# w2 counted first and turned ternary during attention, x loaded in one go, on 8 cores

## The chip, the cores and the metric

The kernel runs on the 8 cores of one Trainium2 chip, with one launch. Each core computes 1,024 rows of the output (half of the query rows of one of four sequences) and there is no communication between cores. The metric is the device time of the slowest core, in microseconds (us), as the median over executions. A profiled execution on the slowest core gives the rows that are read below. Engines: PE is TensorE, ACT is ScalarE, DVE is VectorE, POOL is GpSimd, SP is the engine whose queue here only issues DMAs.

## What is computed

One transformer layer, cut to what matters: grouped-query causal attention, a residual and a layer norm, a gated feed-forward network whose three weight matrices are first turned ternary, again a residual and a layer norm.

```python
def ternary_quant(w):
    s = jnp.mean(jnp.abs(w))
    return jnp.clip(jnp.round(w / s), -1.0, 1.0) * s      # for w1, w3, w2, each as a whole

# x: (4, 2048, 2048); 16 query heads, 4 key/value heads, head size 128; hidden size 5461
q, k, v = x@Wq + bq, x@Wk + bk, x@Wv + bv
attn = softmax(where(causal, -inf, q@k.T / sqrt(128)))
x = layernorm(x + attn @ v)
x = layernorm(x + (silu(x@w1q.T) * (x@w3q.T)) @ w2q.T)
return x
```

The scale s needs the whole of a weight matrix before a single weight can be made ternary. So each core reads w1, w3 and w2 (about 45 MB each in f32) twice: once for the sum of absolute values, once to use them.

## The kernel before

Each engine has its own program, and waits on semaphores are written by hand: `W(engine, name, value)` waits, `INC` counts up. Everything a core holds lies in two big tensors, `ab` (bf16, columns A_...) and `af` (f32, columns F_...), whose areas are reused from stage to stage. `on(engine, fn)` appends fn to an engine's program, so that the order of these calls is the order in which the engine works.

**Projections (L156 to L292).** POOL loads x transposed, casting f32 to bf16 on the way: 16 pieces of 128x1024 (half of the sequence), then wk and wv. PE makes K for 4 groups (32 matmuls each) and V for 8 tiles (16 matmuls each). When that is done (`pm` 12) POOL loads the second half over the first (L198) and PE does the same again. After `pm` 24 POOL loads the query rows (L259) and then one piece of wq for each head (L264); PE makes Q for 16 heads (32 matmuls each, L279). DVE evacuates each unit.

**Sums of absolute values (L297 to L343).** Beside this, SP loads the weights in pieces through two buffers (L324): w1 and w3 in 15 pieces each of up to three chunks (128x6144 f32, 3 MB; the last of each one chunk), w2 in 16 pieces of 128x5504. ACT takes the absolute value of each piece and accumulates (L335). ACT waits for the piece after the one that it works on; SP loads piece i when ACT has done piece i-2. The 30 pieces of w1 and w3 stand in ACT's program ahead of attention. The 16 pieces of w2 stand inside it, one for each head, behind step kc = 7.

**Attention (L345 to L441).** 16 heads of 16 steps (kc). At each step PE makes scores (L356) into psA or psB in turn, ACT takes the exponential (L407), DVE multiplies the diagonal block by a mask (L429), and PE adds the denominator (L375) and the output (L382). In PE's program the scores of a step stand ahead of the denominator and output of the step before; these wait for the mask (`mk`), the scores for the exponential of the step before (`ex`). At a head's end ACT copies the output out (L411).

**Scales and layer norm (L443 to L600)**, then **FFN A (L626 to L733):** for each of 43 chunks SP loads 1 MB of w1 and of w3, DVE makes them ternary (L670, L673), PE multiplies (L710), ACT and DVE make the gated product (L724, L682).

**FFN B (L748 to L865).** SP reloads the layer-norm output (8 x 1 MB), waits for all of it (a checkpoint, L146), then loads w2 in 128 slices of 128x688 f32 through two buffers (L767). DVE makes each slice ternary with two instructions (L787, L790); 8 slices are one unit, double-buffered in A_W2Q. For each of the 16 units PE does 86 matmuls (L826) when DVE has done the unit's 8 slices, then transposes the unit before (L842), between which ACT evacuates (L858) in two halves. DVE adds the transposed result (L803). Layer norm and stores end the kernel.

Of the kernel before, what the change touches and what calls it, by code (L numbers as in the profile page):

```python
# [26 lines left out]
A_XKV = 0  # L27
A_KFM = 16384
A_VTM = 24576
A_WK = 32768  # L30
A_WV = 40960
A_QFM = 32768
A_WQ = 49152
A_PT = 49152
A_MSK = 58368
# [3 lines left out]
A_SQD = 60416  # L39
A_W2Q = 0  # L40
A_CBF = 62464
# [15 lines left out]
F_NS = 300  # L57
F_RC = 304
# [17 lines left out]
def _build_nc(debug_stage=None):  # L76
    nc = bass.Bass("TRN2", target_bir_lowering=False)

    d_xkvT = nc.dram_tensor("xkvT", [EE, SS], F32, kind="ExternalInput").ap()
    d_xqT = nc.dram_tensor("xqT", [EE, 1024], F32, kind="ExternalInput").ap()  # L80
# [11 lines left out]
    d_sp = nc.dram_tensor("x1spill", [1024, EE], F32).ap()  # L92

    cnt = {}

    with contextlib.ExitStack() as ctx:
# [57 lines left out]
        def p0_gp(gpsimd):  # L154
            for ec in range(NEC):
                INC(gpsimd.dma_start(out=abf(A_XKV + ec * 1024, 1024),  # L156
                                     in_=d_xkvT[ec * 128:(ec + 1) * 128, 0:1024]),
                    "lg", 16)
            for g in range(GG):
                INC(gpsimd.dma_start(out=abf(A_WK + g * 2048, 2048), in_=d_wk[g]),  # L160
                    "lg", 16)
            INC(gpsimd.dma_start(out=abf(A_WV, 8192), in_=d_wv), "lg", 16)
# [30 lines left out]
        for half in range(2):  # L193
            if half == 1:
                def p_gp1(gpsimd):
                    gpsimd.wait_ge(sems["pm"], 12)
                    for ec in range(NEC):
                        INC(gpsimd.dma_start(  # L198
                            out=abf(A_XKV + ec * 1024, 1024),
                            in_=d_xkvT[ec * 128:(ec + 1) * 128, 1024:2048]), "lg", 16)  # L200
                on("gpsimd", p_gp1)
            lg_need = LG_KV0 + half * 16 * 16

            for g in range(GG):
                ps = psQK[unit[0] % 4]

                def mk_mm(g=g, ps=ps, lg_need=lg_need):
                    def mm(tensor):
                        W(tensor, "lg", lg_need)
                        last = None  # L210
                        for ec in range(NEC):
                            lhs = abf(A_WK + g * 2048 + ec * 128, 128)
                            for b2 in range(2):
                                last = tensor.matmul(  # L214
                                    ps[:, b2 * 512:(b2 + 1) * 512], lhs,
                                    abf(A_XKV + ec * 1024 + b2 * 512, 512),
                                    start=(ec == 0), stop=(ec == NEC - 1))
# [11 lines left out]
            for tt8 in range(8):  # L229
                tt = half * 8 + tt8  # L230
                ps = psQK[unit[0] % 4]

                def mk_mm(tt8=tt8, ps=ps, lg_need=lg_need):
                    def mm(tensor):
                        W(tensor, "lg", lg_need)
                        last = None
                        for ec in range(NEC):
                            lhs = abf(A_XKV + ec * 1024 + tt8 * 128, 128)
                            last = tensor.matmul(ps[:, 0:512], lhs,
                                                 abf(A_WV + ec * 512, 512),  # L240
                                                 start=(ec == 0), stop=(ec == NEC - 1))
                        return last
                    return mm

                def mk_ev(tt=tt, ps=ps):
                    def ev(vector):
                        return vector.tensor_tensor(
                            abf(A_VTM + tt * 512, 512), ps[:, 0:512],
                            bvrep, ALU.add)
                    return ev  # L250
                proj_unit(mk_mm(), mk_ev())

        LG_KV1 = LG_KV0 + 16 * 16
        LG_XQ = LG_KV1 + 16 * 16
# [48 lines left out]
        for ec in range(NEC):  # L303
            abs_pieces.append(("w2", ec, 1))
# [23 lines left out]
        NPRE = 2 * NW1P  # L328
# [12 lines left out]
        FS_PRE = cnt["fS"]  # L341

        def p_att_tensor(tensor):  # L343
            W(tensor, "pe", NUNITS)
            W(tensor, "lc", LC_CONSTS)  # L345
            for idx in range(257):
# [15 lines left out]
                if idx >= 1:  # L362
# [4 lines left out]
                    W(tensor, "mk", jdx + 1)  # L367
                    if kc == 0:
# [30 lines left out]
        def p_att_scalar_idx(idx):  # L399
            def sfun(scalar, idx=idx):  # L400
# [8 lines left out]
                if kc == 15:  # L409
                    W(scalar, "av", idx + 1)  # L410
                    INC(scalar.activation(abf(A_XKV + h * 1024, 1024), psO[:],  # L411
# [10 lines left out]
        def p_att_vector(vector):  # L422
            W(vector, "lc", LC_CONSTS)
            for idx in range(256):
# [7 lines left out]
                if kc == 15:  # L432
# [3 lines left out]
                    W(vector, "fT", h + 1)  # L436
# [5 lines left out]
        on("vector", p_att_vector)  # L442

        def p_fin_vector(vector):
            W(vector, "fS", FS_ABS)
            vector.reduce_sum(aff(F_P3 + 0, 1), aff(F_PAR + 0, NW1P), AX.X)
            vector.reduce_sum(aff(F_P3 + 1, 1), aff(F_PAR + NW1P, NW1P), AX.X)
            INC(vector.reduce_sum(aff(F_P3 + 2, 1), aff(F_PAR + 2 * NW1P, NEC), AX.X),
# [35 lines left out]
        def p_attb_sync(sync):  # L484
            W(sync, "rc", 16)
            W(sync, "fV", FV_U)
            for t in range(8):
# [12 lines left out]
        def p_ob_tensor(tensor):  # L500
# [4 lines left out]
            for j in range(8):  # L505
                for h in range(HH):
                    if pi >= 2:
                        W(tensor, "fV", FV_U + pi - 1)
                    INC(tensor.transpose(pOT[pi % 2][:],
                                         abf(A_XKV + h * 1024 + j * 128, 128),  # L510
# [249 lines left out]

        def p_fb_sync(sync):
# [10 lines left out]
        def ld_fb(i):  # L772
            return LD_X1R + 16 * min(i + 2, NEC * 8)

        def emit_fb_quant(ec):
            def vfun(vector, ec=ec):
                if ec == 0:
                    W(vector, "fm", FM_FA)
                par = ec % 2
                for q8 in range(8):  # L780
                    i = ec * 8 + q8
                    W(vector, "ld", ld_fb(i))
                    if ec >= 2 and q8 == 0:
                        W(vector, "bm", ec - 1)
                    st = aff(F_W2S + (i % 2) * 688, 688)
                    qq = abf(A_W2Q + par * HIDP + q8 * 688, 688)
                    n1 = INC(vector.tensor_scalar(qq, st, aff(F_UC + 2, 1), None,  # L787
                                                  ALU.is_gt), "bq", 1)
                    W(vector, "bq", n1)
                    INC(vector.scalar_tensor_tensor(qq, st, aff(F_NUC + 2, 1), qq,  # L790
                                                    ALU.is_lt, ALU.subtract), "bq", 1)
            on("vector", vfun)
# [14 lines left out]

        for ec in range(NEC):
            emit_fb_quant(ec)
# [38 lines left out]
        def p_fb_scalar(scalar):  # L848
            for ec in range(NEC):
                par = ec % 2  # L850
                W(scalar, "bm", ec + 1)
                for half in range(2):
                    if half == 0:
                        if ec >= 1:
                            W(scalar, "bt", 2 * ec)
                    else:
                        W(scalar, "bt", 2 * ec + 1)
                    INC(scalar.activation(aff(F_FSC, 512),  # L858
                                          pH[par][:, half * 512:(half + 1) * 512],
                                          AF.Copy, scale=aff(F_NS + 2, 1)), "be", 1)  # L860
        on("scalar", p_fb_scalar)

        emit_fb_stt(NEC - 2)
# [123 lines left out]
```

## Time and profile before

| | us |
|---|---|
| median of 2 runs | 3055.56 (3054.17 to 3056.95) |
| the profiled execution's own time | 3057.19 |
| span of its slowest core (core 5) | 3055.7 |
| spans of the 8 cores | 3031.7 to 3055.7 |
| mean granted clock of the cores | 0.762 to 0.775 |
| PE busy | 1670.4 (55%) |
| ACT busy | 1002.9 (33%) |
| DVE busy | 840.2 (27%) |
| DMA moved | 331.5 MB, mean 108 GB/s |

No engine is busy for most of the span. So the shares over the whole span say little here; the span has to be cut into the stages above, and each is read by itself for the wait that ends last in it. The granted clock is the share of TensorE's 2.4 GHz.

### The profile page before, as it was taken

What the parts mean: (1) busy time and instruction counts of PE and PEld (TensorE: products, weight loads), DVE (VectorE), ACT (ScalarE), POOL (GpSimd) and SP (SyncE); (2) the same over time, 40 slices, a digit from 0 to 9 for tenths busy, and PEclk for the clock granted to TensorE, in tenths of its full rate; (3) what the DMA queues carried; (4) which work ended last, traced back from release to release, by engine and by line L of the source; (5) the groups of instructions that cost most, each with busy time, mean ns of one, the idle gap of its engine ahead of it and who ended that gap; (6) DMA issues with size and microseconds to landing.
All of it is one profiled execution on the core that took longest, in us unless ns stands there. A gap on an engine that the chain in (4) does not pass through costs nothing.

```text
span 3055.7 us, 19750 instructions; the slowest of 8 cores (3031.7 to 3055.7 us)
## 1 busy us (share of the span) xinstructions
PE 1670.4 (55%) x6820; PEld 707.0 (23%) x6820; DVE 840.2 (27%) x1367; ACT 1002.9 (33%) x871; POOL 36.8 (1%) x73
## 2 busy tenths in 40 slices
PE   0733454444554544531687888888872555555550
PEld 0311111111211211110333333333331222222220
DVE  0100000001111111135544444544442333333323
ACT  0323333489999999905100000000000000000025
POOL 1011000000000000000000000000000000000000
PEclk9967767766667666655799999999986777777775
DMA  9587655421111111020533333333324222222212
GB/s 207 162 219 194 206 181 185 169 111 74 74 74 42 69 74 74 0 110 0 207 110 112 123 111 123 111 124 110 118 90 128 74 70 74 70 74 70 74 28 110
DMA packets 59686, 331.47 MB, mean 108 GB/s; under 512 B 5830, under 2 KB 6086, under 8 KB 31302
## 3 DMA queue, kind: packets, MB, share of 16 engines
q1 hardware_dynamic: 49654, 305.05, 29.0%
q0 software_dynamic: 9936, 25.17, 5.1%
q8 instruction: 57, 0.93, 0.1%
q14 instruction: 39, 0.32, 0.0%
HBM read 338.58 MB, written 16.78 MB: 116 GB/s over the span
## 4 chain that ended last, share of the span: by engine, by line
DMA 42%; ACT 23%; DVE 19%; issue 8%; PE 6%; SPq 1%; DVEq 0%; ACTq 0%
DMA af<-w_sb 41%; ACT L407 9%; DVE ab L673 6%; ACT af L335 5%; DVE ab L790 4%; DVE ab L670 4%; ACT ab L407 3%; DVE ab L787 2%; ACT L335 2%; PE psR L392 1%; PE pH L710 1%; PE pH L626 1%; DVE af L524 1%; DMA af<-x1spill 1%; DVE af L590 1%
## 5 line engine op out<-in xcount | busy, mean ns | idle before, releaser
L710 PE MATMUL pH<-ab 128*128 128x512 bf16 x2752 | 648.9, 399 | 141.5 <-DVE ab L682 106.6
L826 PE MATMUL pH<-ab 128*128 128x512 bf16 x1376 | 335.6, 410 | 314.0 <-DVE ab L790 314.0
L710 PEld LDWEIGHTS pH<-ab 128*128 128x128 bf16 x2752 | 276.1, 102 | 513.9 <-issue 229.8
L407 ACT ACT_TABLE_LOAD x256 | 328.4, 1283 | 25.9 <-PE psB L356 16.4
L375 PE MATMUL psR<-ab 128*128 128x512 bf16 (+3 forms) x384 | 132.4, 403 | 338.8 <-DVE ab L429 338.2
L724 ACT ACTIVATE af<-pH,af 128x1024 f32<-128x1024 f32 x43 | 47.9, 1115 | 709.1 <-DVE ab L682 702.4
L826 PEld LDWEIGHTS pH<-ab 128*128 128x128 bf16 x1376 | 142.2, 104 | 503.9 <-issue 365.9
L335 ACT ACTIVATE af<-af 128x6144 f32<-128x6144 f32 (+2 forms) x46 | 229.5, 4989 | 0.5
L670 DVE TENSOR_SCALAR ab<-af 128x2048 bf16<-128x2048 f32 x86 | 110.6, 1287 | 403.5 <-DMA af<-w_sb 403.5
L429 DVE TENSOR_TENSOR ab<-ab 128x128 bf16<-128x128 bf16 x256 | 57.4, 224 | 581.0 <-ACT ab L407 581.0
L858 ACT ACTIVATE af<-pH,af 128x512 f32<-128x512 f32 x32 | 22.0, 687 | 568.1 <-PE pH L842 568.1
L673 DVE SCALAR_TENSOR_TENSOR ab<-af,ab 128x2048 bf16<-128x2048 f32 x86 | 202.2, 2352 | 9.3 <-DVE ab L670 0.5
L335 ACT ACT_TABLE_LOAD x46 | 59.0, 1283 | 432.0 <-DMA af<-w_sb 431.8
L787 DVE TENSOR_SCALAR ab<-af 128x688 bf16<-128x688 f32 x128 | 74.1, 579 | 427.2 <-DMA af<-w_sb 427.2
L382 PE MATMUL psO<-ab 128*128 128x512 bf16 (+3 forms) x384 | 140.4, 425 | 0.0
L375 PEld LDWEIGHTS psR<-ab 128*128 128x128 bf16 x384 | 30.0, 100 | 472.2 <-issue 472.2
L790 DVE SCALAR_TENSOR_TENSOR ab<-af,ab 128x688 bf16<-128x688 f32 x128 | 119.7, 935 | 13.4
L214 PE MATMUL psA<-ab 128*128 128x512 bf16 x64 | 17.9, 449 | 145.1 <-DMA ab<-wv_sb 95.0
L407 ACT ACTIVATE ab<-psA,af 128x1024 bf16<-128x1024 f32 (+7 forms) x128 | 94.8, 741 | 1.5
L407 ACT ACTIVATE ab<-psB,af 128x1024 bf16<-128x1024 f32 (+7 forms) x128 | 94.8, 741 | 1.5
L279 PE MATMUL psA<-ab 128*128 128x512 bf16 x128 | 36.1, 452 | 79.6 <-DMA ab<-wq_sb 79.6
L356 PE MATMUL psA<-ab 128*128 128x512 bf16 x192 | 71.7, 433 | 1.7 <-DVE ab L288 1.7
(90 smaller groups left out, 1113.4 us busy)
## 6 DMA issues: line engine op xcount, KB each, us to landing
af<-w_sb SPq DMA_DIRECT2D x88, 1024.0 KB, 5.0
af<-w_sb SPq DMA_DIRECT2D x28, 3072.0 KB, 12.6
af<-w_sb SPq DMA_DIRECT2D x16, 2752.0 KB, 9.3
af<-w_sb SPq DMA_DIRECT2D x128, 344.0 KB, 3.1
ab<-xkvT POOLq DMA_DIRECT2D x32, 256.0 KB, 27.4
ab<-wq_sb POOLq DMA_DIRECT2D x16, 512.0 KB, 9.8
af<-xq SPq DMA_DIRECT2D x8, 1024.0 KB, 15.3
x1spill<-af SPq DMA_DIRECT2D x8, 1024.0 KB, 11.1
```

What stands on the lines that cost most here:

```text
L335: INC(scalar.activation(buf, buf, AF.Abs, accum_out=aff(F_PAR + i, 1)), "fS", 1)
L356: last = tensor.matmul(ps[:, b2 * 512:b2 * 512 + n2], abf(A_KFM + g * 2048 + kc * 128, 128), abf(A_QFM + h * 1024 + b2 * 512, n2), start=T ...
L375: tensor.matmul(psR[:, b2 * 512:b2 * 512 + n2], ones128, abf(A_PT + OFF[kc] + b2 * 512, n2), start=(kc == 0), stop=stop)
L382: last = tensor.matmul(psO[:, b2 * 512:b2 * 512 + n2], abf(A_VTM + kc * 512 + g * 128, 128), abf(A_PT + OFF[kc] + b2 * 512, n2), start=(kc ...
L407: INC(scalar.activation(abf(A_PT + OFF[kc], N), ps[:, 0:N], AF.Exp, bias=m16col), "ex", 1)
L429: INC(vector.tensor_tensor(pslab, pslab, abf(A_MSK + kc * 128, 128), ALU.mult), "mk", 1)
L670: n1 = INC(vector.tensor_scalar(qq, st, aff(F_UC + uc, 1), None, ALU.is_gt), "bq", 1)
L673: INC(vector.scalar_tensor_tensor(qq, st, aff(F_NUC + uc, 1), qq, ALU.is_lt, ALU.subtract), "bq", 1)
L710: last = tensor.matmul(ps[:, b2 * 512:(b2 + 1) * 512], lhs, abf(A_XKV + ec * 1024 + b2 * 512, 512), start=(ec == 0), stop=(ec == NEC - 1))
L787: n1 = INC(vector.tensor_scalar(qq, st, aff(F_UC + 2, 1), None, ALU.is_gt), "bq", 1)
L790: INC(vector.scalar_tensor_tensor(qq, st, aff(F_NUC + 2, 1), qq, ALU.is_lt, ALU.subtract), "bq", 1)
L826: last = tensor.matmul(ps[:, b2 * 512:(b2 + 1) * 512], lhs, abf(A_G + hc * 1024 + b2 * 512, 512), start=(hc == 0), stop=(hc == NHC - 1))
```

## The change

1. **Layout and loading of x.** x and the query rows come in as [128, 16 x columns], so that POOL loads the whole sequence in 8 pieces of 128x4096 at the start, wk in one piece, and the query rows in 4 pieces. K and V are made for the whole sequence in one pass; there is no second load. Areas in `ab` are moved to make the room.
2. **The order of the sums.** The 16 pieces of w2 come first, then w1 and w3, and all 46 stand in ACT's program ahead of attention (NPRE = NABS).
3. **w2's scale early.** DVE and PE work out the scale of w2 by itself with a few one-column instructions behind the projections.
4. **w2 made ternary in attention.** SP loads each of w2's 16 pieces (128x5504 f32) again during attention, from the end of the sums on; DVE makes one ternary in each head, behind the mask of step kc = 9, with two instructions over 5504 columns, into one buffer; SP stores it to a new DRAM tensor as bf16.
5. **FFN B without DVE's slices.** SP loads each unit's ternary w2 (128x5504 bf16, 1376 KB) from that tensor. Load ec waits for `bm` ec-1 and PE's unit ec waits for load ec+1.
6. **ACT's evacuation in FFN B** stands in a function of its own for each unit; its waits are the same.

The diff, cut to its core:

```diff
-            for ec in range(NEC):
-                INC(gpsimd.dma_start(out=abf(A_XKV + ec * 1024, 1024),
-                                     in_=d_xkvT[ec * 128:(ec + 1) * 128, 0:1024]),
+            for j in range(8):
+                INC(gpsimd.dma_start(out=abf(A_XKV + j * 4096, 4096),
+                                     in_=d_xkvT[:, j * 4096:(j + 1) * 4096]),
                     "lg", 16)
...
-        for half in range(2):
-            if half == 1:
-                def p_gp1(gpsimd):
-                    gpsimd.wait_ge(sems["pm"], 12)
-                    for ec in range(NEC):
-                        INC(gpsimd.dma_start(
-                            out=abf(A_XKV + ec * 1024, 1024),
-                            in_=d_xkvT[ec * 128:(ec + 1) * 128, 1024:2048]), "lg", 16)
-                on("gpsimd", p_gp1)
...
         def p_gp2(gpsimd):
             gpsimd.wait_ge(sems["pm"], 24)
-            for ec in range(NEC):
-                INC(gpsimd.dma_start(out=abf(A_XKV + ec * 1024, 1024),
-                                     in_=d_xqT[ec * 128:(ec + 1) * 128, :]), "lg", 16)
+            for j in range(4):
+                INC(gpsimd.dma_start(out=abf(A_XKV + j * 4096, 4096),
+                                     in_=d_xqT[:, j * 4096:(j + 1) * 4096]),
+                    "lg", 16)
...
+        for ec in range(NEC):
+            abs_pieces.append(("w2", ec, 1))
         for w in ("w1", "w3"):
...
-        for ec in range(NEC):
-            abs_pieces.append(("w2", ec, 1))
...
-        NPRE = 2 * NW1P
+        NPRE = NABS
...
+        def p_w2p_sync(sync):
+            for ec in range(NEC):
+                if ec < 2:
+                    W(sync, "fS", NABS)
+                else:
+                    W(sync, "fq", FQ_MF + 2 * (ec - 1))
+                w2p_ld[("in", ec)] = INC(
+                    sync.dma_start(out=aff(F_ABS + (ec % 2) * 6144, HIDP),
+                                   in_=d_w2[ec]), "ld", 16)
+                if ec >= 1:
+                    W(sync, "fq", FQ_MF + 2 * ec)
+                    w2p_ld[("out", ec - 1)] = INC(
+                        sync.dma_start(out=d_w2q[ec - 1], in_=abf(A_W2QS, HIDP)),
+                        "ld", 16)
...
+        def emit_w2p_quant(ec):
+            def vfun(vector, ec=ec):
+                if ec == 0:
+                    W(vector, "fq", FQ_MF)
+                    W(vector, "pm", 24)
+                W(vector, "ld", w2p_ld[("in", ec + 1)] if ec + 1 < NEC
+                  else w2p_ld[("out", NEC - 2)])
+                st = aff(F_ABS + (ec % 2) * 6144, HIDP)
+                qq = abf(A_W2QS, HIDP)
+                n1 = INC(vector.tensor_scalar(qq, st, aff(F_MF + 1, 1), None,
+                                              ALU.is_gt), "fq", 1)
+                W(vector, "fq", n1)
+                INC(vector.scalar_tensor_tensor(qq, st, aff(F_MF + 2, 1), qq,
+                                                ALU.is_lt, ALU.subtract), "fq", 1)
...
+        for idx in range(256):
+            p_att_vector_idx(idx)
+            h, kc = divmod(idx, 16)
+            if kc == 9:
+                emit_w2p_quant(h)
...
         def p_fb_sync(sync):
+            W(sync, "fm", FM_FA)
             for ec in range(NEC):
-                for q8 in range(8):
-                    i = ec * 8 + q8
-                    if i >= 2:
-                        W(sync, "bq", BQ_FA + (i - 1) * 2)
-                    INC(sync.dma_start(out=aff(F_W2S + (i % 2) * 688, 688),
-                                       in_=d_w2[ec][:, q8 * 688:(q8 + 1) * 688]),
-                        "ld", 16)
+                if ec >= 2:
+                    W(sync, "bm", ec - 1)
+                w2l_ld[ec] = INC(
+                    sync.dma_start(out=ab[:, A_W2Q + (ec % 2) * HIDP:
+                                       A_W2Q + (ec % 2) * HIDP + HIDP],
+                                   in_=d_w2q[ec]), "ld", 16)
...
-                    W(tensor, "bq", BQ_FA + (ec * 8 + 8) * 2)
+                    W(tensor, "ld", w2l_ld[min(ec + 1, NEC - 1)])
```

## Rows read from the trace of the kernel before

**Rows 1.** The stages: window us, busy us of each engine, PEclk, DMA share, GB/s.

```profile
0.00:626.00 626.00, 261.65 (x1028) 108.14 (x1028) 41.88 (x40) 193.90 (x89) 36.77 (x73) 0.78 0.66 191
626.00:1312.00 686.00, 348.50 (x1282) 134.05 (x1282) 86.43 (x407) 633.37 (x578) 0.00 (x0) 0.66 0.16 62
1490.00:2279.00 789.00, 648.92 (x2752) 276.12 (x2752) 363.90 (x215) 49.23 (x44) 0.00 (x0) 0.93 0.33 114
2347.00:2956.00 609.00, 350.81 (x1492) 155.54 (x1492) 203.73 (x352) 21.21 (x30) 0.00 (x0) 0.77 0.26 69
```

**Rows 2.** The chain that ended last, before attention: start us, us, what.

```profile
14.44 36.13 DMA af<-w_sb
57.43 30.97 DMA af<-w_sb
...
203.15 10.01 DMA af<-w_sb
214.52 5.43 ACT af L335 x2
220.01 10.10 DMA af<-w_sb
231.47 5.42 ACT af L335 x2
236.96 10.10 DMA af<-w_sb
...
429.50 13.12 DMA af<-w_sb
...
613.67 9.22 DMA af<-w_sb
```

**Rows 3.** PE in the projections, in order of time: the last V, two Q, the last.

```profile
256.07 3.62 PE L239 MATMUL psO<-ab 128*128 128x512 bf16 x16
308.62 8.48 PE L279 MATMUL psA<-ab 128*128 128x512 bf16 x32 [48.93 <-DMA ab<-wq_sb]
322.90 9.86 PE L279 MATMUL psB<-ab 128*128 128x512 bf16 x32 [5.80 <-DMA ab<-wq_sb]
...
586.62 7.07 PE L279 MATMUL psO<-ab 128*128 128x512 bf16 x32
```

**Rows 4.** ACT's groups by line and shape: busy us, mean ns of one, idle before.

```profile
L335 ACT ACTIVATE af<-af 128x5504 f32<-128x5504 f32 x16 | 76.6, 4790 | 0.2
L335 ACT ACT_TABLE_LOAD x46 | 59.0, 1283 | 432.0 <-DMA af<-w_sb 431.8
```

**Rows 5.** Attention in order of time: w2's sum in head 0; head 6, kc 7 to 12.

```profile
645.42 1.28 ACT L335 ACT_TABLE_LOAD   x1
...
900.46 1.28 ACT L335 ACT_TABLE_LOAD   x1
901.75 4.79 ACT L335 ACTIVATE af<-af 128x5504 f32<-128x5504 f32 x1
906.45 0.19 ACT L335 ACTIVATION_READ_ACCUMULATOR af<-af 128x1 f32 x1
906.65 1.28 ACT L407 ACT_TABLE_LOAD   x1
...
909.95 0.69 ACT L407 ACTIVATE ab<-psB,af 128x512 bf16<-128x512 f32 x1
910.74 0.23 DVE L429 TENSOR_TENSOR ab<-ab 128x128 bf16<-128x128 bf16 x1 [1.77 <-ACT ab L407]
...
912.63 0.23 DVE L429 TENSOR_TENSOR ab<-ab 128x128 bf16<-128x128 bf16 x1 [1.67 <-ACT ab L407]
913.00 0.48 PE L375 MATMUL psR<-ab 128*128 128x384 bf16 x1 [0.56 <-DVE ab L429]
913.60 0.42 PE L356 MATMUL psA<-ab 128*128 128x256 bf16 x1
914.47 1.28 ACT L407 ACT_TABLE_LOAD   x1
```

**Rows 6.** DVE's groups that make weights ternary, by line and shape, columns as [rows 4].

```profile
L673 DVE SCALAR_TENSOR_TENSOR ab<-af,ab 128x2048 bf16<-128x2048 f32 x86 | 202.2, 2352 | 9.3 <-DVE ab L670 0.5
L790 DVE SCALAR_TENSOR_TENSOR ab<-af,ab 128x688 bf16<-128x688 f32 x128 | 119.7, 935 | 13.4
L670 DVE TENSOR_SCALAR ab<-af 128x2048 bf16<-128x2048 f32 x86 | 110.6, 1287 | 403.5 <-DMA af<-w_sb 403.5
L787 DVE TENSOR_SCALAR ab<-af 128x688 bf16<-128x688 f32 x128 | 74.1, 579 | 427.2 <-DMA af<-w_sb 427.2
```

**Rows 7.** The DMA queues' issues: line, count, KB each, median us from issue to landing.

```profile
af<-w_sb SPq DMA_DIRECT2D x88, 1024.0 KB, 5.0
af<-w_sb SPq DMA_DIRECT2D x28, 3072.0 KB, 12.6
af<-w_sb SPq DMA_DIRECT2D x16, 2752.0 KB, 9.3
af<-w_sb SPq DMA_DIRECT2D x128, 344.0 KB, 3.1
```

**Rows 8.** FFN B, in order of time: SP's first issue of w2, PE's units.

```profile
2307.21 20.64 SPq L767 DMA_DIRECT2D af<-w_sb  x6
...
2347.12 21.46 PE L826 MATMUL pH<-ab 128*128 128x512 bf16 x86 [69.26 <-DVE ab L790]
...
2934.33 21.40 PE L826 MATMUL pH<-ab 128*128 128x512 bf16 x86 [13.21 <-DVE ab L790]
2955.57 0.60 PE L842 MATMUL pH<-af 128*128 128x128 f32 x4
2957.10 0.63 PE L842 MATMUL pH<-af 128*128 128x128 f32 x4 [0.93 <-ACT af L858]
```

**Rows 9.** The page's group of FFN B's matmuls: busy us, mean ns, idle before.

```profile
L826 PE MATMUL pH<-ab 128*128 128x512 bf16 x1376 | 335.6, 410 | 314.0 <-DVE ab L790 314.0
```

More of the change, by code:

```diff
@@ L27 @@
 A_XKV = 0
[L28 to L32, printed above, removed]
+A_QFM = 16384
+A_OFM = 0
+A_KFM = 32768
+A_VTM = 40960
+A_WK = 49152
+A_WV = 57344
 A_WQ = 49152
 A_PT = 49152
-A_MSK = 58368
+A_MSK = 65536
 A_G = 16384
@@ L38 @@
 A_W3Q = 64512
-A_SQD = 60416
+A_SQD = 49152
 A_W2Q = 0
-A_CBF = 62464
+A_W2QS = 58368
+A_CBF = 67584
 BF16_COLS = 68608
@@ L57 @@
 F_NS = 300
+F_MF = 16816
 F_RC = 304
@@ L227, in _build_nc @@
                 proj_unit(mk_mm(), mk_ev())
[L229 to L236, printed above, removed]
-                        for ec in range(NEC):
[L238 to L251, printed above, removed]
@@ L253, in _build_nc, with mk_mm, mm, mk_ev @@
-        LG_KV1 = LG_KV0 + 16 * 16
-        LG_XQ = LG_KV1 + 16 * 16
+        for tt in range(16):
+            ps = psQK[unit[0] % 4]
+            def mk_mm(tt=tt, ps=ps):
+                def mm(tensor):
+                    W(tensor, "lg", LG_KV0)
+                    last = None
+                    for ec in range(NEC):
+                        lhs = abf(A_XKV + ec * 2048 + tt * 128, 128)
+                        last = tensor.matmul(ps[:, 0:512], lhs,
+                                             abf(A_WV + ec * 512, 512),
+                                             start=(ec == 0), stop=(ec == NEC - 1))
+                    return last
+                return mm
+            def mk_ev(tt=tt, ps=ps):
+                def ev(vector):
+                    return vector.tensor_tensor(
+                        abf(A_VTM + tt * 512, 512), ps[:, 0:512],
+                        bvrep, ALU.add)
+                return ev
+            proj_unit(mk_mm(), mk_ev())
@@ L341, in _build_nc, with p_mini_v1, p_mini_t1 @@
         FS_PRE = cnt["fS"]
+        def p_mini_v1(vector):
+            W(vector, "fS", NEC)
+            INC(vector.reduce_sum(aff(F_MF + 3, 1), aff(F_PAR + 0, NEC), AX.X),
+                "fq", 1)
+        on("vector", p_mini_v1)
+        def p_mini_t1(tensor):
+            W(tensor, "pe", 39)
+            W(tensor, "fq", 1)
+            INC(tensor.matmul(psR[0:1, 0:1], onescol, aff(F_MF + 3, 1),
+                              start=True, stop=True), "fT", 1)
+        on("tensor", p_mini_t1)
@@ new lines, in _build_nc, with p_mini_v3 @@
+        on("tensor", p_mini_t2)
+        FT_MF2 = cnt["fT"]
+        def p_mini_v3(vector):
+            W(vector, "fT", FT_MF2)
+            vector.tensor_copy(aff(F_MF + 1, 1), psR[:, 4:5])
+            INC(vector.tensor_scalar(aff(F_MF + 2, 1), psR[:, 4:5], -1.0, None,
+                                     ALU.mult), "fq", 1)
+        on("vector", p_mini_v3)
+        FQ_MF = cnt["fq"]
+        w2p_ld = {}
+        def p_w2p_sync(sync):
+            for ec in range(NEC):
+                if ec < 2:
[10 more added lines that the diff above has]
+                        "ld", 16)
+            W(sync, "fq", FQ_MF + 2 * NEC)
+            w2p_ld[("out", NEC - 1)] = INC(
+                sync.dma_start(out=d_w2q[NEC - 1], in_=abf(A_W2QS, HIDP)), "ld", 16)
@@ L806, in emit_fb_stt, with emit_fb_evac, sfun @@
             on("vector", vfun)
+        def emit_fb_evac(ec):
+            def sfun(scalar, ec=ec):
+                par = ec % 2
+                W(scalar, "bm", ec + 1)
+                for half in range(2):
+                    if half == 0:
+                        if ec >= 1:
+                            W(scalar, "bt", 2 * ec)
+                    else:
+                        W(scalar, "bt", 2 * ec + 1)
+                    INC(scalar.activation(aff(F_FSC, 512),
+                                          pH[par][:, half * 512:(half + 1) * 512],
+                                          AF.Copy, scale=aff(F_NS + 2, 1)), "be", 1)
+            on("scalar", sfun)
         for ec in range(NEC):
-            emit_fb_quant(ec)
+            if ec >= 1:
+                emit_fb_evac(ec - 1)
             if ec >= 2:
@@ L846, in _build_nc @@
         on("tensor", p_fb_tensor)
[L848 to L861, printed above, removed]
+        emit_fb_evac(NEC - 1)
         emit_fb_stt(NEC - 2)
```

88 lines of the change are left out of this document (45 added, 43 removed).

## The prediction, made before the changed kernel was run

> **What bounds the kernel now.** I read the stages first [rows 1], because no engine is busy for much more than half of the span. Each stage then got the chain that ended last, or the order of time within it.
>
> Before attention (0 to 626 us) ACT is busy for 194 us and PE for 262 us, so neither sets the end. The chain [rows 2] alternates: a load of weights, then ACT's absolute values, then the next load. The code says why: ACT works on a piece only when the one behind it has landed, and SP loads the next only when ACT is done. Load and sum never overlap. With nothing beside it a 3 MB piece takes 10.1 us to load and 6.85 us on ACT, a period of 16.95 (203.15, 220.01, 236.96). Beside POOL's loads the same piece takes up to 31 us, and 13.1 while wq comes in. The projections end at 586.62 + 7.07 = 593.7 us [rows 3], earlier than the sums (626), so they don't set the stage's end.
>
> In attention (626 to 1312) ACT is busy for 633 of 686 us: it is the bound [rows 1]. w2's sums are 76.6 us of it, and a table load goes with each [rows 4].
>
> FFN A (1490 to 2279) waits for loads and DVE and isn't touched. In FFN B (2347 to 2956) PE has 351 of 609 us [rows 1]. The units start every (2934.33 - 2347.12)/15 = 39.15 us [rows 8], which is 8 slices of 4.9: a 344 KB load (3.1 us [rows 7]), then DVE's 0.58 + 0.94 [rows 6], again without overlap. A unit itself lasts about 21 [rows 9].
>
> **The change, part by part.** The sum is made against the profiled execution's own 3057.2, which is 1.6 above the median of the two runs.
>
> *Sums of w2 ahead of attention.* They lengthen the chain of [rows 2]. Of the 16 loads one stands in it already (613.67, 9.22 us, on which the last piece of w3 waits). So 15 x 9.3 = 139.5 for loads and, for 16 pieces, 1.28 + 4.79 + 0.19 = 6.26 with the wait of about 0.08 behind it, 101.4, on ACT. Together +241. What POOL's loads add to the chain is its contended loads less what the same pieces take alone. The first two are 36.1 (two pieces, about 20 alone) and 31.0 (10.1 alone) [rows 2]. Over all such loads of the chain I get 112 us. POOL moves the same 50 MB (read as f32) after the change, so I leave the 112 where it is. Its bounds: 50 MB at the rate of a lone load (3.15 MB in 10.1 us, 3.2 us/MB) would cost 161, 49 more, if POOL's larger pieces took the engines for themselves; the part that belongs to x and the query rows is 77, and half of it, 39 less, is what larger pieces might win back. Attention would start at 626 + 241 = 867.
>
> *Projections.* One load of 16.8 + 8.4 MB takes the place of two; PE waits longer once and not twice. The Q units that follow still depend on one wq piece each. K, V and Q should end near 594 as before, and now the chain ends at 867, so they have 270 us of cover. Cost 0; without the cover, whatever passes 867. The scale of w2 is a dozen short instructions behind them: 0.
>
> *Attention, what leaves.* 16 times from 900.46 to 906.65 [rows 5], 6.2 us of the engine that bounds it: -99.
>
> *Attention, what comes.* DVE gets 5504 columns behind the mask of kc 9. From two sizes each [rows 6]: TENSOR_SCALAR (1287 - 579)/1360 = 0.52 ns a column, so 3.09 us; the second (2352 - 935)/1360 = 1.04, so 5.95; with 0.1 between, 9.1. The mask of kc 10 is queued behind it, for that waits PE's denominator and output of kc 10, and behind these stand in PE's order the scores of kc 12. ACT can do kc 10 and 11 meanwhile, whose scores are there, and then stands. In head 6: mask of kc 9 ends 910.97, ternary 911.0 to 920.1, mask 10 from 920.1. In the rows the scores of kc 12 end 913.60 + 0.42 - 912.63 = 1.39 after that mask starts, thus at 921.5; ACT begins at 921.6 and not at 914.47. The stall is 7.2 us, x 16 = +115. Lower bound 0 if ACT had run ahead, which its one-step lead over PE rules out; upper bound 9.1 x 16 = 146. Net over attention +16. SP's loads and stores of w2 (2752 KB in 9.3 us) have a head of over 40 us each. For head 0 two pieces land at most 2 x 9.3 us after the last sum; its kc 7 ended 19 us after attention's start (645.42 [rows 5]), and kc 8 and 9 take 2 us each; +0.
>
> *FFN B, the start.* SP issues at 2307.21 and PE starts at 2347.12, 39.9 us later. Now PE waits for two loads of 1376 KB, in bytes one of 2752 KB: 9.3 and some 0.3 of issue. -30.
>
> *FFN B, the period.* Load ec+1 is issued when unit ec-1 has ended, since it overwrites that unit's buffer, and unit ec waits for load ec+1. The two buffers therefore don't overlap anything: each unit is followed by a whole load. Between 1024 KB (5.0) and 2752 KB (9.3) [rows 7] 1376 KB comes to 5.85; with the wake-ups of SP and PE 6.2. The two sets of transposes and the evacuation between them take from 2955.57 to 2957.73 [rows 8] and lie inside this. The unit keeps its length: 335.6 us busy over 16 [rows 9], 21.0. Period 27.2 against 39.15: 15 x -12.0 = -179. The bounds are in the unit. After waits PE runs at half clock at first: the Q unit behind a wait of 5.80 took 9.86 where one without a wait took 7.07 [rows 3], 2.8 more. So a pause of 6 is enough, I take the same loss as now (21.0 - 86 x 0.216 = 2.4 a unit); if the shorter pause kept the clock up, 16 x 2.4 = 38 more are won. Dearer: a load at 7.5 us, 15 x 1.6 = +25.
>
> *Evacuation split.* L335, whose functions hold one activation each, has a table load for each of its 46 [rows 4]; 16 for L858 then, hidden under PE's unit but for the last: +1.3. The Trainium skill, "ScalarE: Activation LUTs", section "What ACT_TABLE_LOAD costs", gives about 2.66 us for a switch of sets, the 1283 ns load and a 1380 ns drain. By it the last would be +2.7, and the sums leaving attention would free 1.4 more each. The rows show no drain here: the activation begins 1.29 us after its table load [rows 5], so I stay with 1.3.
>
> Sum: 3057.2 + 241 - 99 + 115 - 30 - 179 + 1.3 = 3106.5; less 1.6 for the median, **3105 us, +1.6%**. What FFN B wins (209) is a little less than the sums cost in front (241); attention only swaps one interruption for another.
>
> **Rivals.**
> *A, the forecast*, 3085 to 3117, chance 0.49.
> *B, POOL's larger pieces take the DMA engines* from SP's loads, and the chain before attention grows by more than 241. For it: 36.1 and 31.0 us for what takes 10 to 20 alone, while x comes in [rows 2], and now all of x comes at once in pieces of 128x4096. Against it: the bytes are the same, and DMA was at a share of 0.66 over the stage [rows 1]. Half of the bound of 49 gives 3105 + 25 = 3130; from +12 on (attention starting behind 879) it is slower by over 2%. Chance 0.29.
> *C, cheaper, but within 2%*: the clock stays up in FFN B, 3067, or larger pieces of x take less time beside the sums, 3066. For the first: FFN A ran at 0.93 with pauses of 2 to 4 us [rows 1]. Against it: the 9.86 in [rows 3]. The Trainium skill, "DMA: Bandwidth & Descriptors", section "Rules for kernel authors", asks for 1 MiB or more in a DMA, which favours the second; no row shows POOL's pieces alone. Chance 0.17.
> *D, faster by over 2%*: ACT's stall in attention doesn't come, because the exponentials run far enough ahead: 3105 - 115 = 2990. Needed are 111 us less, nearly the whole stall. Against it stands PE's order, scores of kc 12 behind output of kc 10. Chance 0.05.
>
> **Numbers.** 2% of 3055.6 is 61 us, about what a measurement of this kernel can tell from no change; the forecast is 49 above and only 12 short of it. Range 3066 (C) to 3140 (B with half of the dearer load). Within 2%: 0.49 + 0.17 = 0.66; slower 0.29; faster 0.05.
>
> **What would show it.** The last sum's end at 867 (B: behind 879), with w1's and w3's uncontended period still 16.95. ACT waiting about 7 us once in each head, ended by the scores of kc 12, and heads of 43.5 us ((900.46 - 645.42)/6 = 42.5 before [rows 5]). PE's units of L826 every 27 us, released by the load from w2's ternary copy, each beginning at half clock; at 25 the clock stayed up. The first unit 10 us behind SP's first load. I would be wrong from the ground if the chain before attention overlapped load and sum somewhere, or if a head's loads of w2 came too late for DVE.

## The result, and the profile after

| | before | after |
|---|---|---|
| median us | 3053.84 (10 executions) | 3093.76 (11 executions) |
| ratio to before, 95% interval | | 1.0141, [1.0109, 1.0173] |
| the profiled execution's own time | 3057.19 | 3093.93 |
| span of its slowest core | 3055.7 (core 5) | 3092.1 (core 1) |

The change costs 1.4%; the forecast was 1.6%, 3105 us. Now and then an execution has the cores of one pair or die at a lower clock and takes 1 to 3% longer; ratios leave the clearly slow ones out, but after_spread's holds two such of three, and of combo4, which has no ratio, I give all four times.

The stages of the changed kernel, in the columns of [rows 1]:

```profile
0.00:859.00 859.00, 264.58 (x1032) 109.22 (x1032) 42.32 (x44) 291.85 (x137) 16.43 (x34) 0.71 0.60 188
859.00:1560.00 701.00, 332.61 (x1282) 134.57 (x1282) 226.89 (x439) 535.42 (x530) 0.00 (x0) 0.68 0.25 98
1738.00:2527.00 789.00, 641.77 (x2752) 273.53 (x2752) 362.86 (x214) 49.21 (x44) 0.00 (x0) 0.94 0.33 114
2527.00:2565.00 38.00, 0.00 (x0) 0.00 (x0) 1.28 (x1) 0.00 (x0) 0.00 (x0) 0.54 0.83 295
2565.00:2990.00 425.00, 348.10 (x1489) 154.58 (x1490) 23.41 (x112) 39.19 (x44) 0.00 (x0) 0.88 0.13 47
```

Against [rows 1]: the stage before attention went from 626 to 859 us, attention from 686 to 701, FFN A stayed at 789, and FFN B's units went from 609 to 425. In attention DVE's busy time rose from 86 to 227 us and ACT's fell from 633 to 535, yet the stage got longer: ACT works less and waits more.

The chain before attention, its first load, its uncontended part and its end (start us, us, what; it answers to [rows 2]):

```profile
17.59 34.16 DMA af<-w_sb
...
692.23 10.20 DMA af<-w_sb
709.28 10.27 DMA af<-w_sb
726.39 10.02 DMA af<-w_sb
...
828.06 9.93 DMA af<-w_sb
```

The loads start 17.1 us apart with 10.2 us of load in each, the rhythm that was 16.95 before, and now they do so until 838. PE has finished the projections long before: the last Q unit, then the first denominator of attention, which waited 300 us for the first mask.

```profile
551.01 7.07 PE L272 MATMUL psO<-ab 128*128 128x512 bf16 x32
...
862.93 1.01 PE L443 MATMUL psR<-ab 128*128 128x512 bf16 x2 [300.46 <-DVE ab L498]
```

A head of attention at steps kc 9 to 12, all engines in order of time (it answers to [rows 5]):

```profile
1142.31 0.23 DVE L498 TENSOR_TENSOR ab<-ab 128x128 bf16<-128x128 bf16 x1 [1.77 <-ACT ab L475]
1142.45 3.08 DVE L402 TENSOR_SCALAR ab<-af 128x5504 bf16<-128x5504 f32 x1
...
1145.44 0.58 ACT L475 ACTIVATE ab<-psB,af 128x384 bf16<-128x384 f32 x1
1145.63 5.95 DVE L405 SCALAR_TENSOR_TENSOR ab<-af,ab 128x5504 bf16<-128x5504 f32 x1
1151.50 0.35 DVE L498 TENSOR_TENSOR ab<-ab 128x128 bf16<-128x128 bf16 x2
...
1151.87 0.48 PE L443 MATMUL psR<-ab 128*128 128x384 bf16 x1 [7.86 <-DVE ab L498]
...
1152.46 0.42 PE L422 MATMUL psA<-ab 128*128 128x256 bf16 x1
...
1153.02 1.28 ACT L475 ACT_TABLE_LOAD   x1 [6.99 <-PE psA L422]
```

One can read the whole stall from top to bottom. DVE's two long instructions stand behind a mask. The next mask starts 9.2 us after that one (1151.50 - 1142.31), where [rows 5] have 1.9. PE's denominator waits 7.86 us for it, behind the denominator come the scores of kc 12, and only then does ACT go on, after 6.99 us of idle time.

FFN B's start and units (it answers to [rows 8]):

```profile
2556.36 113.07 SPq L846 DMA_DIRECT2D ab<-w2qs  x6
...
2565.65 21.32 PE L901 MATMUL pH<-ab 128*128 128x512 bf16 x86 [38.80 <-DMA ab<-w2qs]
2593.09 21.25 PE L901 MATMUL pH<-ab 128*128 128x512 bf16 x86 [6.12 <-DMA ab<-w2qs]
...
2948.60 21.00 PE L901 MATMUL pH<-ab 128*128 128x512 bf16 x86 [4.35 <-DMA ab<-w2qs]
2971.43 18.73 PE L901 MATMUL pH<-ab 128*128 128x512 bf16 x86
```

The first unit starts 9.3 us behind SP's issue (39.9 before) and the units follow at 27.35 us (39.15 before), each released by its load, the last one alone by none. That last unit took 18.73 us where the others took 21; the granted clock is 1.00 in it (2971 to 2990) and 0.88 in the second (2593 to 2614).

### The profile page after: what moved, and what is told of

It reads as the page before. It is cut to its first block, busy times and chain, and to the rows that moved or that the text cites. A ratio compares the mean times of both kernels' runs of the same rounds, so it can differ in the third digit from the quotient of the medians.

```text
span 3092.1 us, 19125 instructions; the slowest of 8 cores (3076.4 to 3092.1 us)
## 1 busy us (share of the span) xinstructions
PE 1648.9 (53%) x6824; PEld 706.6 (23%) x6824; DVE 792.5 (26%) x1147; ACT 1022.1 (33%) x886; POOL 16.4 (1%) x34
## 4 chain that ended last, share of the span: by engine, by line
DMA 36%; ACT 24%; PE 17%; DVE 13%; issue 8%; SPq 0%; DVEq 0%; ACTq 0%
DMA af<-w_sb 31%; PE pH L901 11%; ACT L475 9%; ACT af L328 7%; DVE ab L750 6%; DVE ab L747 3%; DMA ab<-w2qs 3%; ACT ab L475 3%; ACT L328 2%; PE psR L443 1%; PE psR L460 1%; PE pH L787 1%; PE pH L703 1%; DVE af L601 1%; PE psO L450 1%
## 5 line engine op out<-in xcount | busy, mean ns | idle before, releaser
L862 DVE TENSOR_TENSOR af<-pH,af 128x128 f32<-128x128 f32 x128 | 26.8, 280 | 444.2 <-PE pH L917 444.2
L405 DVE SCALAR_TENSOR_TENSOR ab<-af,ab 128x5504 bf16<-128x5504 f32 x16 | 95.2, 5952 | 1.7
## 6 DMA issues: line engine op xcount, KB each, us to landing
af<-w_sb SPq DMA_DIRECT2D x28, 3072.0 KB, 10.2
```

Of the source, the lines that this page charges most:

```text
L405: INC(vector.scalar_tensor_tensor(qq, st, aff(F_MF + 2, 1), qq, ALU.is_lt, ALU.subtract), "fq", 1)
```

## The experiments

Each ran beside the kernel before on the same chip, and ratios are to that. The chip was not the same for all runs (the kernel before took 3050.3, 3057.2 and 3058.1 us on the three of them), so differences of a few microseconds between two runs go by the ratios. Start and end of attention are given by the first and the last exponential into psA on the slowest core: 627.6 and 1299.9 us before, 861.2 and 1547.1 in the changed kernel. The eight cores of one run start attention up to 32 us apart, so where a few microseconds matter I give the mean of the eight: 618.9 before, 853.6 in the changed kernel.

**order_only.** The kernel before, with w2's pieces moved to the front and all sums ahead of attention.

```diff
+        for ec in range(NEC):
+            abs_pieces.append(("w2", ec, 1))
         for w in ("w1", "w3"):
...
-        NPRE = 2 * NW1P
+        NPRE = NABS
```

> The kernel before with w2's sums first and all 46 sums ahead of attention, and nothing else. If the chain before attention adds load and sum, attention starts near 865 (+241 by the working, +234 as the changed kernel has it) and each head is 6.2 us shorter, 36.3 us: time 3055 + 238 - 99 = 3194. Rival: the changed kernel's late start comes from its other loads, not from the sums; then attention starts much earlier than 860 and the time is below 3150. Second rival: heads don't shrink by 6.2 because the sum in a head gave PE room that is now missing; then the time is up to 3293.

Measured 3189.4 us, ratio 1.0457 [1.0433, 1.0480]. Its attention (columns of [rows 1]):

```profile
861.00:1447.00 586.00, 333.89 (x1282) 131.66 (x1282) 86.38 (x407) 533.79 (x528) 0.00 (x0) 0.72 0.00 1
```

The first exponential comes at 861.6 us, as in the changed kernel (861.2); the means are 854.7 and 853.6. So the late start is what putting w2's sums ahead of attention costs, +234, and the other parts of the change add nothing to it. From the first exponential to the last (1435.2) it takes 573.6 us, before 672.3 (1299.9 - 627.6): 98.7 less for 16 sums, against 99 in the working. Nothing was hidden behind ACT's sums, and the second rival falls.

**noquant.** DVE's ternary work in attention cut to 128 columns; the rest of w2's ternary copy is left out.

```diff
-                st = aff(F_ABS + (ec % 2) * 6144, HIDP)
-                qq = abf(A_W2QS, HIDP)
+                st = aff(F_ABS + (ec % 2) * 6144, 128)
+                qq = abf(A_W2QS, 128)
```

> The changed kernel, in which DVE makes only 128 of the 5504 columns of each w2 piece ternary in attention (the rest of w2's ternary copy is not computed); all waits and DMAs stay. If DVE's 9.1 us behind the mask of kc 9 are what stops ACT, the wait of 7 us in each head goes, heads take 36.2 us, and the time is 3094 - 113 = 2981. If SP's loads and stores of w2 slowed the heads, or the waits for them, less than half of that comes back: above 3037.

Measured 2978.5 us, ratio 0.9769 [0.9748, 0.9790]. ACT's groups by shape, the exponentials' table loads, which take the idle time before each (columns of [rows 4]), first of the changed kernel:

```profile
L475 ACT ACT_TABLE_LOAD x256 | 328.4, 1283 | 138.6 <-PE psA L422 117.7 <-PE psB L422 16.6 <-issue 0.3
```

and of noquant:

```profile
L475 ACT ACT_TABLE_LOAD x256 | 328.4, 1283 | 28.4 <-PE psB L422 18.3 <-PE psA L422 5.0 <-issue 0.3
```

ACT's idle time falls by 110 us, and the time by 115. The loads and stores of w2 ran on, and they cost attention next to nothing: from the first exponential to the last it takes 575.7 us here and 573.6 in order_only, which has no such loads and stores.

**after_spread and spread2** (the same kernel twice). The same ternary work in 8 slices of 688 columns, two instructions each.

```diff
-            if kc == 9:
-                emit_w2p_quant(h)
+            if 4 <= kc <= 11:
+                emit_w2p_quant(h, kc - 4)
```

> The changed kernel, in which DVE makes each w2 piece ternary in 8 slices of 688 columns behind the masks of kc 4 to 11, 1.6 us each, where DVE waits 1.7 to 2.2 us for ACT. If ACT's stall is the length of the one block behind a mask, it goes though the work stays: heads of about 36.3 us, 3094 - 16 x 6.9 = 2984, as without the ternary work (2979). If the sum of DVE's work counts, the slices' fixed costs make it longer: 3094 or above.

> after_spread once more, unchanged, since only one of its three executions had all cores at the same clock. 2984 expected, as that one execution gave and as the working says (3094 - 16 x 6.9).

after_spread gave 3027.5, 3016.5 and 2984.5 us, ratio 0.9841 [0.9785, 0.9898], too wide to tell 2% from less. spread2, the repetition, gave 2988.7 us, ratio 0.9765 [0.9741, 0.9788]. In spread2 ACT's groups by shape read

```profile
L476 ACT ACT_TABLE_LOAD x256 | 328.4, 1283 | 34.0 <-PE psB L423 23.9 <-PE psA L423 5.2 <-issue 0.3
```

and in order of time, between two masks:

```profile
1107.82 0.23 DVE L499 TENSOR_TENSOR ab<-ab 128x128 bf16<-128x128 bf16 x1 [0.25 <-ACT ab L476]
1107.96 0.57 DVE L403 TENSOR_SCALAR ab<-af 128x688 bf16<-128x688 f32 x1
...
1108.64 0.94 DVE L406 SCALAR_TENSOR_TENSOR ab<-af,ab 128x688 bf16<-128x688 f32 x1
...
1109.82 0.23 DVE L499 TENSOR_TENSOR ab<-ab 128x128 bf16<-128x128 bf16 x1 [0.25 <-ACT ab L476]
```

DVE does all of the work and is free 0.25 us before the next mask. The cost was the length of one block in front of a mask and not the amount of work. Cut in 8 the same work costs about as little as none: the ratios are 0.9765 and 0.9769 (noquant), and attention takes 579.1 and 575.7 us, as means of the eight cores. This version beats the kernel before by 2.3%.

**after_tri.** A third buffer for w2 in FFN B, over the area of w1's ternary copy.

```diff
-                if ec >= 2:
-                    W(sync, "bm", ec - 1)
+                if ec >= 3:
+                    W(sync, "bm", ec - 2)
...
-                    W(tensor, "ld", w2l_ld[min(ec + 1, NEC - 1)])
+                    W(tensor, "u%d" % (ec % 3), 16 * (ec // 3 + 1))
```

> The changed kernel with a third buffer for w2 in FFN B and a semaphore for each, so that load ec+1 is issued when unit ec-2 has ended and unit ec waits for its own load alone. If each unit is followed by a whole load of 5.9 us because of the buffer, the pause shrinks to the transposes' 2.4 us. Clock lost as now: a unit every 23.4 us and not 27.4, 14 times, 3094 - 56 = 3038. Clock kept by the shorter pause: every 21 us, 3004. Rival: the pause is the transposes and the evacuation with its table load, and the load is only what ends it last; then less than 15 us is won.

Measured 2997.9 us, ratio 0.9800 [0.9774, 0.9826]. PE in FFN B in order of time, then that stretch in the columns of [rows 1]:

```profile
2626.22 0.60 PE L915 MATMUL pH<-af 128*128 128x128 f32 x4
2627.75 0.63 PE L915 MATMUL pH<-af 128*128 128x128 f32 x4 [0.93 <-ACT af L875]
2628.21 18.72 PE L899 MATMUL pH<-ab 128*128 128x512 bf16 x84
2646.77 0.60 PE L915 MATMUL pH<-af 128*128 128x128 f32 x4
```

```profile
2567.00:2893.00 326.00, 311.20 (x1457) 147.33 (x1487) 23.45 (x112) 39.20 (x44) 0.00 (x0) 1.00 0.17 64
```

No unit but the first waits for a load, the pause is 2.0 us and the units follow at 20.55. Of the 6.8 us won in each (27.35 - 20.55) the load's wait is 4.4 and the other 2.4 are the clock: the granted clock is 1.00, 2.4 GHz, all through, where the changed kernel has 0.88 over its FFN B, and a unit takes 18.6 us and not 21. The cheaper of the two outcomes expected came (3004 expected). No unit waits for ACT's evacuation and its table load either.

**after_own.** A wait of its own for each piece of the sums.

```diff
-                                   in_=_abs_src(p)), "ld", 16)
+                                   in_=_abs_src(p)), "la" if i % 2 == 0 else "lb", 16)
...
-                W(scalar, "ld", LD_CONSTS + 16 * min(i + 2, NABS))
+                W(scalar, "la" if i % 2 == 0 else "lb", 16 * (i // 2 + 1))
```

> The changed kernel, in which each piece of the sums has a wait of its own (two more semaphores, one for each buffer), so that ACT takes a piece when it has landed and the load of the next runs meanwhile. If the chain before attention is load and sum in turn, it becomes loads end to end: 46 loads of 9 to 10 us are 438, POOL's 50 MB at 3.2 us/MB 161, so it ends near 620; the projections, now beside a busier DMA, near 600 to 660. Attention starts at 620 to 660, time 2855 to 2895. Rival: the stage is bound by what DMA can move with all cores at it; then attention still starts behind 800 and the time is above 3035.

Measured 2878.5 us, ratio 0.9443 [0.9422, 0.9464]. The stage before attention, cut where the sums end (columns of [rows 1]):

```profile
0.00:567.00 567.00, 214.68 (x847) 90.09 (x864) 35.44 (x35) 290.92 (x137) 14.85 (x31) 0.83 0.97 282
567.00:643.00 76.00, 45.44 (x165) 18.21 (x168) 6.86 (x9) 1.93 (x3) 1.59 (x3) 0.76 0.36 95
```

All 46 sums are done at 569 us and not at 860, with the DMA engines at a share of 0.97 and not 0.60. Now the Q units set the end, and attention starts at 644.2. The edit frees w1's and w3's pieces too, so the 217 us of earlier start are not to be put against w2's 234 alone. The fair comparison is with before_own below, the same edit in the kernel before, which has no sums of w2 ahead of attention and starts it at 646.0. So with own waits w2's sums cost nothing ahead of attention; what they cost in the changed kernel came with the wait for the piece behind.

The Q units have the same kind of wait, in both kernels: unit h waits for the wq piece behind its own (`LG_XQ + 16 * min(h + 2, HH)`), which POOL loads only when unit h - 1 is done.

**before_own.** The same edit in the kernel before.

> The kernel before with a wait of its own for each piece of the sums, the edit that takes 215 us off the changed kernel. There it worked because the sums' chain ended 300 us after the projections. Here the projections end 32 us before the sums, and with the loads end to end they get later (643 us in the changed kernel with this edit). If attention starts at the later of the two chains, it starts at 630 to 645 and the time is 3045 to 3075: nothing won. Rival: the waits alone decide, then 30 x 6.85 us are won and the time is near 2860.

Measured 3074.4 us, ratio 1.0070 [1.0045, 1.0096]: slower. PE in the projections there, the first Q unit, the last two and attention's first scores:

```profile
406.04 9.96 PE L279 MATMUL psA<-ab 128*128 128x512 bf16 x32 [94.99 <-DMA ab<-wq_sb]
...
626.58 8.93 PE L279 MATMUL psR<-ab 128*128 128x512 bf16 x32 [5.81 <-DMA ab<-wq_sb]
635.35 7.07 PE L279 MATMUL psO<-ab 128*128 128x512 bf16 x32
644.07 0.59 PE L356 MATMUL psA<-ab 128*128 128x512 bf16 x2 [1.65 <-DVE ab L288]
```

The last Q unit ends at 642 us and ended at 594 before [rows 3]. It is x that comes late, and not wq: the first Q unit starts at 406 us, where it started at 309, with the DMA engines at a share of 0.97 over the first 350 us. The sums are done at 409, and the 16 Q units then take 236 us where they took 285, each of the middle ones behind a wait of about 6 us for wq with the DMA engines at 0.40. The stage has two chains, and the shorter one was only 5% behind. The same edit is worth -215 us in one kernel and +16 to +21 in the other.

**x_only and x_small.** Part 1 of the change alone, with x in 8 pieces of 128x4096, and with the same layout in 32 pieces of 128x1024.

```diff
-            for j in range(8):
-                INC(gpsimd.dma_start(out=abf(A_XKV + j * 4096, 4096),
-                                     in_=d_xkvT[:, j * 4096:(j + 1) * 4096]),
+            for j in range(32):
+                INC(gpsimd.dma_start(out=abf(A_XKV + j * 1024, 1024),
+                                     in_=d_xkvT[:, j * 1024:(j + 1) * 1024]),
```

> The kernel before with the loading of x and the areas changed, and nothing else (parts 1 of the change). The theory: attention started at 860 us and not at 867 because all of x in larger pieces costs the sums' chain some 7 us less than 112. Then the sums' chain ends near 619 us instead of 626, and the time is about 3047 (-7, 0.2%). Rival: the 7 us came from w2's smaller pieces beside POOL's loads, and this kernel stays at 3054. Rival B of the prediction, larger pieces taking the DMA engines: the chain ends behind 638, time 3066 or more.

> x_only (parts 1 of the change alone, 3065 us), in which POOL loads the same new layout of x in 32 pieces of 128x1024 and not 8 of 128x4096. In x_only the first two pieces of w1 landed at 74 us and not at 51, and attention began at 640 us and not at 627. If the size of POOL's pieces is the cause, the first sum is done near 57 us again and the time is 3050 to 3054. If it is that all of x comes at once, the first sum stays near 81 us and the time near 3065.

x_only: 3064.9 us, ratio 1.0052 [1.0034, 1.0069]. x_small: 3055.1 us, ratio 0.9985 [0.9970, 1.0000]. The chain of x_only at its start:

```profile
1.01 73.30 another core or an unknown queue
...
81.16 28.79 DMA af<-w_sb
```

and of x_small:

```profile
12.62 33.52 DMA af<-w_sb
52.99 18.91 DMA af<-w_sb
78.75 22.50 DMA af<-w_sb
```

With large pieces the first two pieces of w1, issued at 16 us, have landed only at 74, and with small ones, issued at 13, at 46; on all eight cores ACT starts at 74 to 76 and at 46 to 47. My expectation for x_only (7 us faster) was wrong in sign. The size of POOL's pieces matters: it is rival B's mechanism, at 0.5% (about 16 us) where I gave it 25 us. The traces show less of it than the times. Attention starts at 625.3 us with large pieces and at 620.1 with small ones (means; 639.9 and 636.9 on the slowest cores, 618.9 and 627.6 in the kernel before). So of the 28 us of the first landing only 3 to 5 are left at the start of attention, and where the rest of the 16 comes from isn't shown.

**after_small.** The changed kernel with x in 32 pieces.

> The changed kernel, in which POOL loads x in 32 pieces of 128x1024 and not 8 of 128x4096. Parts 1 alone cost 0.5% with the large pieces and nothing with the small ones (3065 and 3055). If large pieces hold back SP's loads in the changed kernel too, the small ones win the same 10 to 15 us: 3080. If it matters only for w1's pieces of three chunks and not for w2's single rows, which now stand first, the time stays 3090 to 3094.

Measured 3090.4 us, ratio 1.0099 [1.0078, 1.0119]. The interval overlaps that of the changed kernel (from 1.0109), so this is inconclusive: a gain of up to 0.9% is possible, and so is no gain. In the changed kernel w2's pieces stand first, and its first two landed at 52 us beside the large pieces of x, at 39 beside the small ones; the mean start of attention is 853.6 and 850.4. Why w1's pieces of three chunks were held back more than w2's single rows wasn't settled.

**combo4 and combo5.** The changed kernel with own waits, slices and three buffers; the first three loads of FFN B ahead of the reload; four buffers for wq. In combo5 also x in 32 pieces.

```diff
-                if h >= 2:
-                    gpsimd.wait_ge(sems["pm"], 24 + (h - 1))
-                INC(gpsimd.dma_start(out=abf(A_WQ + (h % 2) * 2048, 2048),
-                                     in_=d_wq[h]), "lg", 16)
+                if h >= 4:
+                    gpsimd.wait_ge(sems["pm"], 24 + (h - 3))
+                INC(gpsimd.dma_start(out=abf(A_WQ + (h % 4) * 2048, 2048),
+                                     in_=d_wq[h]), "q%d" % (h % 4), 16)
...
-                    W(tensor, "lg", LG_XQ + 16 * min(h + 2, HH))
+                    W(tensor, "lg", LG_XQ)
+                    W(tensor, "q%d" % (h % 4), 16 * (h // 4 + 1))
```

> The changed kernel with the causes taken away together: a wait of its own for each piece of the sums, ternary work in 8 slices, three buffers in FFN B with the first three loads issued ahead of the reload of the layer norm's output, and four buffers for wq in the free area of wk and wv. From the changed kernel's stages: 859 us before attention become 570 to 600 (DMA end to end), attention 16 x 36.3 = 581 for 694, the start of FFN B 10 for 38, its units 23.4 for 27.4: 2620 to 2660. If the parts hold each other up (DMA shared by more at once), above 2700.

> combo4 with x in 32 small pieces. combo4 had 2590 in the executions in which all cores ran at the same clock. There SP keeps two loads in flight all the time, so POOL's small pieces should get less of the engines than its large ones, x would be in later, and with it K, V and Q: attention starts up to 20 us later, 2590 to 2610. If the sums' chain sets the start even there, up to 10 us less: 2580.

combo4's four executions took 2589.7, 2591.0, 2659.5 and 2661.4 us, and I go by the first two. combo5: 2581.5 us, ratio 0.8438 [0.8417, 0.8459]. Its first two stages (columns of [rows 1]):

```profile
0.00:585.00 585.00, 225.97 (x1012) 101.73 (x1032) 42.33 (x44) 293.36 (x139) 29.20 (x58) 0.90 0.97 276
585.00:1165.00 580.00, 331.69 (x1236) 130.82 (x1261) 265.56 (x644) 528.58 (x522) 0.00 (x0) 0.71 0.30 115
```

combo4 came out 30 us under the lower end of what I expected, mostly since I had priced the units of FFN B at 23.4 and they take 20.6 (after_tri). For combo5 I expected 2590 to 2610 from a later x, and that was wrong. The other case came (2580): in both combos the last sum sets the start of attention, at 593.5 us in combo4 and 585.7 in combo5 (means 587.8 and 580.7), and the small pieces of x let the first load of w2 land 10 us earlier (38 and 28 us, means). Before attention the DMA engines are now nearly all in use, at 0.97, and in attention ACT is the bound again. The gain is 15.6% against the kernel before, with the design of the changed kernel.

## Why the prediction was right

The first and main step was the chain before attention: +241 by the working, +234 in the trace (first exponential at 627.6 and 861.2). order_only gives the same 234 with nothing else changed. The 7 us less are a loss beside POOL's loads that is smaller than the 112 I carried over. The loads of the changed kernel's chain come to 542.5 us, by my estimate 101 more than the same pieces take alone at 9.3 and 10.1 us, where the kernel before has 413.2 and 111; against these 10 us stand 3 by which the first load starts later (17.59 and 14.44). I first put the smaller loss down to x's larger pieces. But order_only, with the old loading, has 106, and x_only is slower and not faster; why the loss shrinks isn't settled. The projections were given 594 us and end at 558, with 300 us of cover.

Attention: -99 and +115 by the working, net +16. The first to last exponential of psA grew from 672 to 686 us, 14. Separately, order_only has -99 and noquant gives back 115 of time and 110 of ACT's idle time. DVE's durations from two sizes [rows 6] were 3.09 and 5.95, measured 3.08 and 5.95; the stall was 7.2, measured 6.99 in the head shown and 6.9 as the mean of the 16 (110/16). In head 0 DVE starts on w2 at 883.29, at once behind the mask of kc 9, so the loads were in time.

FFN B: the start -30, measured -30.6. The units -179: from the first unit's start to the last's it took 587.2 us before and 405.8 after, -181. The last unit needs no load that isn't there, which I had missed (4 us), and the others took 27.35 and not 27.2. The clock went as the Q unit behind a wait of 5.80 us had shown [rows 3]: units of 21 us, each pause costing 2.4. That one unit was a dear example, though: in before_own 15 Q units behind waits of 5.7 us and more took 8.35 to 9.99 us, which is 1.3 to 2.9 above the 7.07. after_tri bounds this from the other side; at a pause of 2.0 the clock stays at 2.4 GHz, and its 18.6 us for 86 matmuls are the 0.216 each for which the prediction names no row. The pauses of FFN A do not stand in [rows 1] either; in order of time two of them are 2.09 and 2.11 us (before 1717.27 and 1735.04).

The evacuation's split put 16 table loads into the trace (20.5 us together), none of them in front of a unit. An activation starts 1.30 us after its table load starts there (2587.05 and 2588.35), and so it does where the function changes to Silu (1763.04 and 1764.34). So the drain that the Trainium skill, "ScalarE: Activation LUTs", section "What ACT_TABLE_LOAD costs", adds to a switch does not show in this kernel.

Sum of what was measured: +234, +14, -31, -181 give +36, and the two profiled executions differ by 36.7. By the working it was +49, so the forecast lay 11 us above the median. The largest misses are the 7 us of the chain and some 5 of the stall. The terms all came out a little cheaper than forecast, so the sum isn't right by errors that cancel.

Of the rivals, B named a mechanism that exists. In the kernel before it costs 0.5% (x_only), but in the changed one attention starts at 861.2 with large pieces of x and at 861.6 in order_only with the old loading, and small pieces bring it 3 us forward (after_small, means). C and D did not come: the clock fell in each pause, and ACT's lead of one step was no cover.

Not tried: the exponentials stand in functions of their own and have a table load each, 256 times, 328 us of ACT's time in attention in every version (the rows of its table loads above), while FFN B's 32 evacuations in one function had a single one before. What one function for attention would bring was not run.

## What to carry to other kernels

A load and an operation that wait for each other in turn cost their sum, and work moved into such a chain is paid in full, here with the DMA engines at a share of only 0.60. Look for the wait that covers one transfer more than it needs before moving work there. Before mending one chain look at how far behind the next one is; here the same edit won 215 us in one kernel and lost 16 in the other. A block of work put on a partly idle engine costs what of its length exceeds the lead of the engine that waits behind it, so cut it to the gaps: here a block of 9.1 us cost 7 us a head, and in eight slices almost nothing.

## What the runs showed of the hardware beyond what I expected

With POOL's casting loads in pieces of 128x4096 SP's first two loads of 3 MB landed at 74 us, with pieces of 128x1024 at 46 (x_only, x_small), for the same bytes and with all eight cores alike. A unit of 86 matmuls of 512 columns takes 18.6 us behind a pause of 2.0 us with transposes and an idle 0.9 in it, and 21.0 behind one of 6 with 4.4 idle at its end; so a wait of 4.4 us for data cost 6.8.
